# Sixteen attention heads in two output tiles of eight instead of four tiles of four, with loads and splits reordered

**Profile.** The page is one execution under the profiler, slowest core; times in us unless marked ns, Lnnn a source line. Parts: engine busy times, 40 slices in busy tenths (PEclk is TensorE's granted clock), DMA queues, the critical chain, the costliest instruction groups (busy, mean ns, idle before and its releaser), DMA issues. The chain is left out here.

```text
span 1517.4 us, 31454 instructions
## 1 busy us (share of the span) xinstructions
PE 1360.5 (90%) x8188; PEld 1073.2 (71%) x8189; DVE 856.3 (56%) x2394; ACT 705.0 (46%) x1879; POOL 549.1 (36%) x636
## 2 busy tenths in 40 slices
PE   4988998999999999999257999999888899999998
PEld 3876665777777777777144667776665789999997
DVE  7869981333333333333437577666648576666666
ACT  2433333444444444444044777777756444444443
POOL 1002554333333333332566656776253111111110
PEclk8968998999999999999668999999999999999999
DMA  4025103777565656733432121121120000000000
GB/s 104 0 83 141 33 13 108 220 210 232 178 199 176 186 165 200 224 118 100 129 116 80 46 62 48 59 63 42 37 84 22 8 15 15 15 14 14 14 7 15
DMA packets 98384, 136.40 MB, mean 90 GB/s; under 512 B 19899, under 2 KB 82307, under 8 KB 98275
## 3 DMA queue, kind: packets, MB, share of 16 engines
q1 hardware_dynamic: 55315, 61.41, 13.2%
q0 software_dynamic: 15456, 48.62, 11.9%
q10 hardware_dynamic: 27504, 25.05, 4.8%
HBM read 103.01 MB, written 32.01 MB: 89 GB/s over the span
## 5 line engine op out<-in xcount | busy, mean ns | idle before, releaser
L1232 PE MATMUL ps<-wgu,xT 128*128 (+1 forms) x892 | 306.4, 467 | 2.6 <-ACT xT L1015 1.2
L762 POOL DMA_INDIRECT xg<-n_rows,idx x191 | 180.6, 946 | 292.4 <-DVE wS L2046 198.3
L1232 PE MATMUL ps<-wdn,hT 88*128 (+1 forms) x892 | 227.1, 379 | 1.4 <-ACT hT L1025 0.8
L2196 DVE TENSOR_REDUCE nmx<-ps 128x1 f32<-128x333 f32 x256 | 127.2, 498 | 133.3 <-PE ps L1232 132.8
L1232 PEld LDWEIGHTS ps<-wgu,xT 128*128 128x128 f32 x892 | 154.2, 192 | 53.7 <-issue 4.7
L1110 ACT ACTIVATE pD<-ps,nmx 128x333 f32<-128x333 f32 x256 | 138.7, 544 | 95.8 <-DVE nmx L2196 84.8
L2049 DVE TENSOR_TENSOR hC<-sg,ps 128x176 f32<-128x176 f32 x191 | 64.5, 338 | 180.3 <-ACT sg L1066 178.9
L1232 PEld LDWEIGHTS ps<-wdn,hT 88*128 88x128 f32 x892 | 152.9, 190 | 15.2 <-ACT yC L1020 1.0
L2052 DVE COPY hT<-ps 88x256 f32<-88x256 f32 x191 | 80.4, 421 | 131.3 <-PE ps L1318 131.3
L779 POOL DMA_INDIRECT yg<-y_rows,slotG x128 | 123.0, 961 | 78.4 <-issue 30.2
L1524 PE MATMUL ps<-ident,pD 128*128 128x128 f32 x768 | 129.5, 279 | 23.0 <-DVE pT L2202 22.4
(11 more groups left out here) (304 smaller groups left out, 3040.4 us busy)
## 6 DMA issues: line engine op xcount, KB each, us to landing
y_rows<-yC ACTq DMA_DIRECT2D x191, 128.0 KB
wgu<-in_wgu SPq DMA_DIRECT2D x64, 352.0 KB
wdn<-in_wdn SPq DMA_DIRECT2D x64, 176.0 KB
xg<-n_rows,idx POOLq DMA_INDIRECT x191
kraw<-in_kD SPq DMA_DIRECT2D x8, 308.0 KB, 2.8
x<-in_x SPq DMA_DIRECT2D x4, 512.0 KB, 4.5
n_rows<-nB SPq DMA_DIRECT2D x4, 512.0 KB, 3.4
xg<-n_rows SPq DMA_DIRECT2D x16, 128.0 KB, 2.1
```

Source lines behind the costliest of these rows:

```text
L762: pool.indirect_dma_start(out=xg[:, b % XS, :], out_offset=None, in_=n1_rows, in_offset=bass.IndirectOffsetOnAxis(ap=idx[:, b:b + 1], axis ...
L1232: return pe.matmul(o, lhsT, rhs, start=start, stop=stop, **kw)
L2196: dve.tensor_reduce(nmx[:, k:k + 1], ps[:, score_bank(k), 0:NK1], AX, ALU.max, negate=True).then_inc(d_mx, 1)
```

**Old kernel.**

| what | value |
|---|---|
| median of 3 runs | 1522.43 us |
| the profiled execution's own time | 1519.14 us |
| span of its trace | 1517.4 us |
| TensorE busy | 1360.5 us, 90% |
| VectorE busy | 856.3 us, 56% |
| ScalarE busy | 705.0 us, 46% |
| GpSimd busy | 549.1 us, 36% |
| mean granted TensorE clock | 0.95 |

**Task.**

```python
qkv = (x @ w_qkv.T).reshape(B, N, 3, H, D).transpose(2, 0, 3, 1, 4)   # H = 16 heads of D = 16
q, k, v = (qkv[0], qkv[1], qkv[2])
k = jnp.concatenate([extra_k, k], axis=2)     # 77 context keys + 256 tokens
v = jnp.concatenate([extra_v, v], axis=2)
attn = jax.nn.softmax(jnp.einsum('bhnd,bhmd->bhnm', q * scale, k), axis=-1)
out = jnp.einsum('bhnm,bhmd->bhnd', attn, v)
out = out.transpose(0, 2, 1, 3).reshape(B, N, C)
return out @ w_proj.T + b_proj
```

**Change tried.** Groups have eight heads instead of four: two neighbouring heads share 32 columns. The stationary values of an even head are [v, 0] and those of an odd one [0, v], both accumulating into the same 32 rows of PSUM. The heads are taken in the order 0, 2, 1, 3, 4, 6, 5, 7 and so on. The copy of the projected values becomes two strided ones, and each load of the context's values two DMAs. `attU` has one buffer instead of two. The zeros are written in six pieces in the experts' loop. In SyncE's queue the context's values are loaded after what else a batch loads or stores, and raw weights are asked for earlier. On GpSimd the first two splits and the first batch's keys come ahead of the 11 gathers left of batch 1, and later splits ahead of or between other work rather than after the wait for a group's sums.

```diff
@@ -27,8 +27,10 @@
 H1, DH1 = 16, 16
 HP1 = H1 // 2
 NPAR = P // (2 * DH1)
-HG1 = 4
+HG1 = 8
 HPV = 2
+HQ = P // 32
+ORDER = [4 * g + h for g in range(H1 // 4) for h in (0, 2, 1, 3)]
 NG1 = H1 // HG1
 UNITS = 4 + HP1
 NK1 = NKEY + SEQ
...
             wproj = s("wproj", [P, NG1, D])
             bproj = s("bproj", [P, D])
             qP = s("qP", [P, HP1, 2, SEQ], F32R)
-            v1 = s("v1", [P, 2, 3, H1, DH1])
+            v1 = s("v1", [P, 2, 3, HP1, 4, DH1])
             nmx = s("nmx", [P, TB * H1])
             pD = s("pD", [P, AHEAD, NK1])
             pT = s("pT", [P, 2 * HPV, 3, SEQ])
             den = s("den", [P, NG1, HG1, TB])
             rec = s("rec", [P, NG1, HG1, TB])
             recX = s("recX", [P, TB, HG1, P // HG1])
-            attU = s("attU", [P, 2, SEQ])
+            attU = s("attU", [P, SEQ])
             attN = s("attN", [P, NG1, SEQ])
...
+        def head_of(k):
+            return ORDER[k // TB]
...
-        E_VE_AT, E_POW_AT, E_RSTD_AT, E_NORM_AT = 12, 16, 18, (19, 20)
-        E_TURN_AT, E_COPY_AT, E_LOGITS_AT, E_TAKE_AT = (22, 24), (23, 25), 26, 27
...
-        E_SUMS = 2
+        E_VE_AT, E_POW_AT, E_RSTD_AT, E_NORM_AT = 12, 14, 18, (19, 20)
+        E_TURN_AT, E_COPY_AT, E_LOGITS_AT, E_TAKE_AT = (23, 25), (24, 26), 27, 28
+        ZERO_PIECES = 6
+        E_SUMS = 1
...
@@ -598,12 +608,15 @@
                 dst = wraw[:, k % 2, :]
                 sp.dma_start(dst.rearrange("p (c n) -> p c n", c=2) if 6 <= k < 10 else dst, src).then_inc(r_ld[k % 2], 16)
 
-            def load_ctx(b, r):
+            def load_keys(b):
                 after(sp, d_ck, CK * b)
                 sp.dma_start(kraw[:], A["kD"][b]).then_inc(d_ctx, 16)
-                if not (isinstance(b, int) and b < 2):
+
+            def load_values(b):
+                if b >= 2:
                     sp.wait_ge(d_pv, H1 * (b - 1))
-                sp.dma_start(v1[0:NKEY, r, 0, :, :], A["ctx"][b][:, D:2 * D].rearrange("k (h d) -> k h d", h=H1)).then_inc(d_cv[r], 16)
+                for e in range(2):
+                    sp.dma_start(v1[0:NKEY, b % 2, 0, :, 3 * e, :], A["ctx"][b][:, D:2 * D].rearrange("k (p e d) -> e k p d", p=HP1, e=2)[e]).then_inc(d_cv[b % 2], 16)
 
             def store_nT(b):
                 sp.wait_ge(e_in, e_copied(b, TB - 1))
@@ -619,8 +632,11 @@
 
             load_raw(0)
             load_raw(1)
-            load_ctx(0, 0)
-            load_ctx(1, 1)
+            load_keys(0)
+            sp.wait_ge(d_zero, ZERO_PIECES)
+            load_values(0)
+            load_values(1)
+            load_keys(1)
             sp.dma_start(ga13[:, :, 0:E1], A["gw1"].rearrange("(c p) n -> p c n", p=P)).then_inc(ld_e, 16)
             sp.dma_start(ga13[:, :, E1:], A["a13"].rearrange("(c p) n -> p c n", p=P)).then_inc(ld_e, 16)
             sp.dma_start(b2T[:], A["b2"]).then_inc(ld_e, 16)
...
@@ -629,21 +645,26 @@
             load_raw(2)
             load_raw(3)
             for b in range(BATCH):
+                if b == BATCH - 2:
+                    sp.wait_ge(k_red, 2 * NT)
+                    load_raw(6)
+                    load_raw(7)
+                if b == BATCH - 1:
+                    sp.wait_ge(d_p, UNITS * BATCH)
+                    load_nT(0)
+                    load_nT(1)
                 if b + 2 < BATCH:
-                    load_ctx(b + 2, b % 2)
+                    load_keys(b + 2)
                 if b == BATCH - 3:
                     load_raw(4)
                     load_raw(5)
                 if b == BATCH - 2:
-                    sp.wait_ge(k_red, 2 * NT)
-                    for k in range(6, 12):
+                    for k in range(8, 12):
                         load_raw(k)
-                if b == BATCH - 1:
-                    sp.wait_ge(d_p, UNITS * BATCH)
-                    load_nT(0)
-                    load_nT(1)
                 if b:
                     store_nT(b - 1)
+                if b + 2 < BATCH:
+                    load_values(b + 2)
             store_nT(BATCH - 1)
 
 
...
@@ -808,10 +829,6 @@
 
                 pool.wait_ge(ve_ready, phase + 1)
                 pool.tensor_tensor(r0D[:, s, :], veD[:, s, :], half[:, 0:2 * TB].rearrange("p (s t) -> p s t", s=2)[:, s, :], ALU.pow).then_inc(pow_ready, 1)
-
-            power_d(4, slice(0, 1))
-            for n in range(FIRST_GATHERS, TB * TOPK):
...
@@ -865,7 +882,7 @@
                 pool.tensor_copy(recX[:], rec[:, g, :, :].rearrange("p h t -> p t h").unsqueeze(3).broadcast_to([P, TB, HG1, P // HG1])).then_inc(d_rx, 1)
 
             GATHER_STEP = STEPS // (TB * TOPK)
-            SUM_AFTER = (TB * HG1 - GATHER_STEP, TB * HG1 + GATHER_STEP)
+            SUM_AFTER = (6, 10)
 
             def sum_rows(b, r):
 
...
@@ -878,6 +895,18 @@
                 after(pool, k_used, t - 2 * TB + 1)
                 pool.tensor_tensor(ysum[:, q, :], yg[:, q, 0, :], yg[:, q, 1, :], ALU.add).then_inc(k_red, 2)
 
+            def long_work(b, quarter):
+                if b == BATCH - 3:
+                    split(2 + quarter)
+                if b == BATCH - 2 and quarter < 3:
+                    split(6 + 2 * quarter)
+                    split(7 + 2 * quarter)
+                if last_batch(b) and quarter == 0:
+                    f_rest_nT(0)
+                    f_masks(0)
+                if last_batch(b) and quarter == 2:
+                    f_rest_lT(0)
+
             def pool_batch(b, s, i):
                 if b == 0:
                     pool.wait_ge(k_red, 2 * TB)
@@ -886,34 +915,28 @@
                     power_d(5, slice(1, 2))
                     for k in range(FIRST_GATHERS, TOPK):
                         gather_row(2, 0, 0, k)
-                    spread_rec(0, 0)
                     for k in range(TOPK):
                         gather_row(2, 0, 1, k)
                 if to_come(b + 1):
                     add_bias(b + 1)
-                for g in range(NG1):
-                    for n in range(TB * TOPK // NG1):
-                        at = TB * HG1 * g + GATHER_STEP * n
-                        if to_come(b + 3):
-                            gather_in_turn(b + 3, g * TB * TOPK // NG1 + n, STEPS * b + at)
-                        if at in SUM_AFTER and b and to_come(b + 2):
-                            sum_rows(b + 2, SUM_AFTER.index(at))
-                        if at == (FIRST_VE_AT if b == 0 else VE_AT) and to_come(b + 2):
-                            power_d(b + 6, slice(s, s + 1))
-                        if at == E_POW_AT and b:
-                            e_power(b - 1)
-                    if b or g:
-                        spread_rec(b, g)
-                    if b == BATCH - 3:
-                        split(2 + g)
-                    if b == BATCH - 2 and g < NG1 - 1:
-                        split(6 + 2 * g)
-                        split(7 + 2 * g)
-                    if last_batch(b) and g == 0:
-                        f_rest_nT(0)
-                        f_masks(0)
-                    if last_batch(b) and g == NG1 - 2:
-                        f_rest_lT(0)
+                if b == 0:
+                    spread_rec(0, 0)
+                for n in range(TB * TOPK):
+                    at = GATHER_STEP * n
+                    if to_come(b + 3):
+                        gather_in_turn(b + 3, n, STEPS * b + at)
+                    if at in SUM_AFTER and b and to_come(b + 2):
+                        sum_rows(b + 2, SUM_AFTER.index(at))
+                    if at == (FIRST_VE_AT if b == 0 else VE_AT) and to_come(b + 2):
+                        power_d(b + 6, slice(s, s + 1))
+                    if at == E_POW_AT and b:
+                        e_power(b - 1)
+                    if (at + GATHER_STEP) % (TB * HG1) == 0:
+                        g = at // (TB * HG1)
+                        if b or g:
+                            spread_rec(b, g)
+                    if (n + 1) % 4 == 0:
+                        long_work(b, n // 4)
                 if to_come(b + 2):
                     context(b + 2, s)
                 if b == BATCH - 2:
...
@@ -942,8 +965,11 @@
 
             split(0)
             split(1)
+            power_d(4, slice(0, 1))
             pool.wait_ge(ld_d, 64)
             context(0, 0)
+            for n in range(FIRST_GATHERS, TB * TOPK):
+                gather_row(1, 1, *divmod(n, TOPK))
             pool.wait_ge(d_gate, 1)
             add_bias(0)
             context(1, 1)
...
+                    for e in range(2):
+                        i = act.copy(v1[:, r, 1:3, :, 3 * e, :], ps[:, bank, :].rearrange("p (t h e d) -> p t h e d", t=TB, h=HP1, e=2)[:, :, :, e, :])
                 elif j == U_Q:
                     i = act.activation(kqh[:, 1, :, :], two, ACT.Copy, scale=float(DH1) ** -0.5)
...
                 after(act, d_pt, STEPS * b + last_in_bank(k) + 1)
                 act.activation(pD[:, k % AHEAD, :], ps[:, score_bank(k), 0:NK1], ACT.Exp, bias=nmx[:, k:k + 1],
```

(49 more changed lines are left out.)

**Forecast.** TensorE was taken to set the pace in layer 1's attention. The terms 12 + 3.5 + 5 + 2.5 - 1 make 22 us saved, for a forecast of 1500 us, range 1491 to 1511.

**Outcome.** The kernel now needs 1.9% less time.

The changed kernel takes 1492.04 us (median of 8 runs, 1489.46 to 1494.0), and the kernel before 1520.52 us beside it (8 runs, 1517.9 to 1522.45). The ratio is 0.9813 with a 95% interval from 0.9802 to 0.9825: 28.5 us faster.

A forecast was written before the change was run, and what follows sets the result against it.

The forecast's parts named there:

- 1.8 us of its work a batch is 14.4 us, counted as 12: Attention of layer 1: fewer projection matmuls (1.36 us) and transposes (0.44 us) a batch on TensorE; 12 us gained.
- 32 stationary columns instead of 16 cost nothing: Products with the values in attention: same number and 256 moving columns, so no change expected.
- The first placing matmul's wait of 5.11 us: Start of attention: GpSimd's first splits now ahead of 11 gathers; power for first norm costs about 1.5 us; 3.5 gained.
- 4.91 us before spread sums: Sums at 1102 us: the raw load a split waited for is issued before the blocking one; about 5 us gained.
- 3.17 us before transposes: At 1131 us, behind VectorE waiting for a power after two splits: the wait should mostly go; 2.5 us gained.
- Six clearings in the experts' loop and a second copy of the values a batch: Added work in the experts' loop and in each batch of attention; 1 us lost.
- The strongest way to the other side: Attention: late groups of eight, clearings and reordered loads open TensorE waits of some 3 us a batch; near 1527 us; slower 0.03.

The follow-up runs named there:

- the packing alone: The changed kernel with SyncE's order, GpSimd's order at the start and the step of the last norm's power put back; 1505.38 us, ratio 0.9900.

**Why the prediction was right, and where its sizes were off.**

The forecast was 1500 us with a range from 1491 to 1511, and the kernel takes 1492.04, near the lower end. **The measured gain of 28.5 us has two main causes. Eight heads a group take work off TensorE, which sets the pace: with only that work put back the kernel took 1503.00 us, 11.0 us more. And the orders of loads and GpSimd's work remove waits of TensorE and the slow clock behind them: with the orders alone, four heads a group kept, the kernel took 1507.93 us where the kernel before took 1519.27, 11.3 us less.** Eight heads a group with the old orders took 1505.38 us, 13.9 us less, so that the two parts alone make 25.2 us. That the raw loads ahead of the blocking value loads carry most of the orders' part is read from the trace (GpSimd's wait of 16.76 us for one, before spread sums that TensorE needed, is gone) and not from a run of its own.

- *TensorE bounds the attention, so 1.8 us of its work a batch is 14.4 us, counted as 12.* The mechanism is right and the size nearly: 11.0 us by the run with the work put back. From the starts of the projections a batch got shorter by about 2.1 and 0.9 us in turn (47.29 to 45.23, 48.35 to 47.47, 47.41 to 45.22, 48.58 to 47.60 us), 1.5 on average. In the run with the work put back the same four batches took 191.60 us, as before the change (191.63).
- *32 stationary columns instead of 16 cost nothing.* Right: twelve of these instructions take 1.42 us from start to the next start (846.68 to 848.10 us), and took 1.40 us before (846.26 to 847.66 us).
- *The first placing matmul's wait of 5.11 us for GpSimd's first splits gives 3.5 us.* Mis-sized: it gave nothing that the medians show. With GpSimd's order at the start alone put back the kernel took 1492.32 us. The forecast let the first norm come 1.5 us later, for the splits now ahead of its power; it came 4.2 us later (761.75 to 765.93 us), and the placing matmuls began where they had (776.00 and 775.96 us). Two parts make the 4.2 us: the power starts 1.75 us later (759.27 to 761.02 us), and VectorE's chain behind it, which took 1.6 us from the power's end to the end of the norm, takes 4.0 us, since VectorE's instructions are stretched while GpSimd works (shown in the last section). The projections behind the norm then took 0.9 us longer, with a granted clock of 0.50 instead of 1.00 from 768 to 772 us; 4.2 and 0.9 make up the 5.11 us.
- *The waits in the two batches with splits, 4.91 us before spread sums and 3.17 us before transposes, give 5 and 2.5 us.* Right in cause, too small: the two batches that hold them fell by 9.3 us with the orders alone (103.60 to 94.29 us), though the second wait only shrank to 1.96 us. Missing was the clock behind a wait. In the 5 us behind the one of 4.91 us the mean granted clock was 0.66 of 2.4 GHz. In the 4.7 us behind the other it was 0.65. At the full clock that work would have taken some 3.3 us less (an estimate from these two figures), and 4.91, 1.2 and 3.3 make 9.4.
- *Six clearings in the experts' loop and a second copy of the values a batch cost 1 us.* Not seen: the last matmuls of the experts' loop start at 728.39 us after and 728.18 before, and ScalarE is busy 701.1 us instead of 705.0.
- *Left out: the first batch.* In the profiled executions it got 6.9 us shorter (57.90 to 51.02 us), 5.4 of it by the packing alone (52.51 us). Before, TensorE waited 2.75 us there for the second group's spread sums, which stood behind eight gathers on GpSimd, and then ran slowly. With groups of eight the first group's sums are due at the same step, but the spread now stands ahead of these gathers (815.33 instead of 825.93 us), and the wait is gone. So this is a gain of order that came with the groups. TensorE's own work in this stretch fell only by two pairs of transposes, 0.44 us, which leaves about 5 us of the packing's 5.4 that stood in no term of the forecast.

With it the terms add up: 22 forecast, less 3.5 for the start, less 1 for the packing's work (11.0 instead of 12), plus 1.8 for the two waits (9.3 instead of 7.5), plus 1 for the loss that did not come, plus 5 at most for the first batch, make 25.3 of the 28.5 us measured. That the sum came as near as it did is partly luck: a term that gave nothing and one that was left out have opposite signs.

The wait in the first batch and what stood before it, TensorE and GpSimd before the change, then GpSimd after it:

```profile
826.39 0.69 PE L1550 MATMUL ps<-ident,recX 128*128 128x128 f32 x2 [2.75 <-POOL recX L865]
```

```profile
824.98 0.95 POOL L779 DMA_INDIRECT yg<-y_rows,slotG  x1 [0.30 <-issue]
825.93 0.41 POOL L865 COPY recX<-rec 128x256 f32<-128x256 f32 x1
```

```profile
815.33 0.40 POOL L882 COPY recX<-rec 128x256 f32<-128x256 f32 x1
815.90 0.99 POOL L800 DMA_INDIRECT yg<-y_rows,slotG  x1 [0.17 <-issue]
```

The granted clock in the first batch, before the change and then after it, by busy time in two stretches (the third number from the right):

```profile
820.00:828.00 8.00, 3.26 (x18) 2.64 (x16) 5.47 (x9) 3.02 (x9) 6.30 (x8) 0.84 0.33 98
828.00:836.00 8.00, 7.14 (x34) 4.07 (x33) 2.74 (x9) 3.32 (x8) 3.48 (x5) 0.73 0.23 69
```

```profile
820.00:828.00 8.00, 5.73 (x39) 4.07 (x37) 6.02 (x12) 3.86 (x13) 6.17 (x7) 1.00 0.36 107
828.00:836.00 8.00, 6.47 (x47) 4.57 (x45) 3.71 (x11) 7.08 (x18) 5.09 (x7) 1.00 0.31 93
```

Without the wait TensorE does 39 and 47 instructions in the two stretches instead of 18 and 34. But the full clock there is not the change's alone. With the packing alone, with GpSimd's start put back and with TensorE's work put back, in this order, the wait is gone too, and the clock still fell:

```profile
824.00:828.00 4.00, 3.82 (x16) 2.47 (x18) 2.55 (x7) 1.74 (x7) 2.98 (x4) 0.58 0.32 98
```

```profile
824.00:828.00 4.00, 3.73 (x17) 2.58 (x18) 3.26 (x8) 1.78 (x6) 3.09 (x4) 0.67 0.37 109
```

```profile
824.00:828.00 4.00, 4.00 (x20) 2.23 (x18) 1.72 (x5) 1.29 (x5) 3.08 (x4) 0.62 0.35 109
```

These three took 52.51, 52.50 and 52.61 us for the first batch, so about 1.5 of the 6.9 us belong, as far as these runs show, to the one profiled execution of the changed kernel. On the other side, the orders alone kept the wait (2.90 us) and took 55.58 us, 2.3 less than before, with a granted clock of 1.00 instead of 0.60 from 852 to 856 us. How much of the first batch's gain the removed wait is worth therefore stays open, between about 3 and 5 us.

The strongest way to the other side, new waits of 3 us a batch from wide groups, did not come: after the change the trace shows no wait of TensorE for spread sums at all.

**What to carry to other kernels.**

Where TensorE is busy nearly all the time at its full clock, count the starts of its instructions: padding operands with zeros so that fewer and fuller tiles go on is worth what those starts say. A wait of TensorE is dearer than its length when the granted clock falls behind it, so price a wait by the batch it stands in and not by its idle time, and look at the same stretch in several runs before a difference of the clock is put down to a change. And when work on GpSimd is moved ahead of a chain on VectorE, look at what both engines do at the same time before counting the move as a gain.

**What was not expected of the hardware.**

Small VectorE instructions that start while GpSimd casts or multiplies tensors are stretched. Timeline of VectorE after the change, at the first norm (start, busy, instruction), and of GpSimd in the same time:

```profile
759.14 0.95 DVE L2212 TENSOR_SCALAR veD<-mvD 128x2 f32<-128x2 f32 x1
...
762.66 1.08 DVE L1819 TENSOR_SCALAR r1D<-r1D 128x2 f32<-128x2 f32 x1
...
763.98 1.81 DVE L2222 TENSOR_SCALAR nS<-x,mvD,rstdD 128x256 f32<-128x256 f32 x2
```

```profile
759.03 2.03 POOL L838 CAST place<-wraw 128x1024 fp32r<-128x1024 f32 x2
...
762.50 1.22 POOL L866 TENSOR_TENSOR ktmp<-kM,klow 128x616 f32<-128x616 f32 x1
763.80 1.49 POOL L868 TENSOR_TENSOR kM<-kraw,ktmp 128x616 fp32r<-128x616 f32 x1
```

The same three instructions of VectorE with GpSimd's order at the start put back, where it only issues gathers:

```profile
759.90 0.17 DVE L2212 TENSOR_SCALAR veD<-mvD 128x2 f32<-128x2 f32 x1
...
761.38 0.17 DVE L1819 TENSOR_SCALAR r1D<-r1D 128x2 f32<-128x2 f32 x1
...
761.78 0.77 DVE L2222 TENSOR_SCALAR nS<-x,mvD,rstdD 128x256 f32<-128x256 f32 x2
```

An instruction on two elements a partition takes 1.08 us instead of 0.17, and it ends at 763.74 us, just as GpSimd's multiplication ends (762.50 + 1.22 = 763.72 us). The Trainium skill says of this, in "SBUF — State Buffer", section "Who interferes with whom", that VectorE and GpSimd contend for one port pair when VectorE's instruction uses two ports (it counts `tensor_scalar` among those that can), and that whichever issues second is blocked until the first has finished. The trace agrees in the blocking: the stretched instruction ends with GpSimd's, and takes 0.17 us where GpSimd has no such work. That the instruction used two ports, no run here shows.

Before the change the granted clock fell from 1.00 to a mean of 0.66 behind a wait of TensorE of 4.91 us and to 0.65 behind one of 3.17 us, and single stretches show the lower of its two levels, 1.2 GHz (0.50, from 750 to 760 us, where TensorE does nothing).
